# Gated cross-attention and LoRA block: the low part of the first gated tile ahead of the x statistics and the second gate

## The diff under test

Only orders change, in the parts that are written out for batches 0 and 1. VectorE does hct low of tile 0 and the group variance of batch 1 right after the group means, then x's statistics of batch 2 interleaved with the group scalars, then the second gate, and only then the scalars (variance, negated mean) of x. ScalarE makes hct high of tile 0 ahead of the high parts of ctx of batch 2. GpSimd does the group's rstd of batch 1 ahead of the rstd of x and of the residual sums.

```diff
@@ GpSimd
             last.then_inc(up_split, 1)
+            rstd_group(1)
             rstd_x(2, 0)
             rstd_x(2, 1)
             pool.wait_ge(tf_bias_ready, 1)
             residual_first()
-            rstd_group(1)
             ctx_low_pieces(2, 0)
             ctx_low_pieces(2, 1)
             add(0, 0)
@@ ScalarE
             exps(0, 0)
+            hct_high(0, 0)
             ctx_high(2, 0)
             ctx_high(2, 1)
             exps(0, 1)
-            hct_high(0, 0)
             x_center(2, 0)
             x_center(2, 1)
             x_scaled_high(2, 0)
@@ VectorE
             gate(0, 0)
             group_means(1)
+            hct_low(0, 0)
+            group_var(1)
             x_stat(2, 0)
+            group_scalars(1)
+            x_stat(2, 1)
+            gate(0, 1)
             x_scalars(2, 0)
             x_neg(2, 0)
-            x_stat(2, 1)
             x_scalars(2, 1)
             x_neg(2, 1)
-            gate(0, 1)
-            group_var(1)
-            hct_low(0, 0)
-            group_scalars(1)
             x_scaled_low(2, 0)
             x_scaled_low(2, 1)
             hct_low(0, 1)
```

## The computation

```python
def xattn(inp_q, ctx):                       # inp_q = layernorm(x)
    t, p, g = (einsum('oc,bcd->bod', W, v) for W, v in ((Wt, ctx), (Wp, inp_q), (Wg, ctx)))
    att = sum(pg * gg, axis=-1, keepdims=True)          # by group
    y = einsum('goi,bgid->bgod', Wzg, att * tg)
    return groupnorm(y) * gn_w + gn_b + ctx
def ffn(xf):                                 # xf = layernorm(x1)
    topk_p, topk_i = top_k(softmax(xf @ W_router.T), 2)
    combine = sum(one_hot(topk_i, 8) * (topk_p / sum(topk_p))[..., None], axis=1)
    h = einsum('nd,erd->ner', xf, A_stack) * combine[..., None]
    return xf @ W_base.T + b_base + einsum('ner,eor->no', h, B_stack) * 2.0
x1 = x + tanh(g_xattn[0]) * xattn(layernorm(x), ctx)
out = x1 + tanh(g_ffn[0]) * ffn(layernorm(x1))
```

## The kernel as it stood

| | before |
|---|---|
| median of 3 runs | 408.44 us (407.9 to 409.17) |
| the profiled execution | 406.07 us, span 404.3 us |
| TensorE matmul busy | 387.7 us, 96% |
| VectorE busy | 280.1 us, 69% |
| GpSimd busy | 177.2 us, 44% |
| ScalarE busy | 158.0 us, 39% |
| TensorE busy from 70 to 75 us | 0.46 of 5.00 us, granted clock 0.96 |
| TensorE busy from 75 to 80 us | 5.00 of 5.00 us, granted clock 0.69 |
| TensorE busy from 105 to 145 us | 40.00 of 40.00 us, granted clock 1.00 |

### Its profile

The page is one execution under the profiler, slowest core; times in us unless marked ns, Lnnn a source line. Parts: engine busy times, 40 slices in busy tenths (PEclk is TensorE's granted clock), DMA queues, the critical chain, the costliest instruction groups (busy, mean ns, idle before and its releaser), DMA issues.

```text
span 404.3 us, 6054 instructions
## 1 busy us (share of the span) xinstructions
PE 387.7 (96%) x2080; PEld 359.9 (89%) x2080; DVE 280.1 (69%) x704; ACT 158.0 (39%) x241; POOL 177.2 (44%) x109
## 2 busy tenths in 40 slices
PE   8999697699999999999999999999999999999996
PEld 7877596698999889998899989998899988998996
DVE  4999999998887189853898268871888535461801
ACT  4883752634514344044513335143440443043020
POOL 0378976919433446047151455344360470021601
PEclk9999899899999999999999999999999999999999
DMA  7991032016100700025000520007000110001102
GB/s 251 394 385 42 2 105 103 0 54 207 55 0 15 296 3 0 0 88 224 0 0 0 229 82 0 0 30 281 0 0 0 52 52 2 0 2 52 54 1 105
DMA packets 12095, 31.98 MB, mean 79 GB/s; under 512 B 1584, under 2 KB 5808, under 8 KB 12080
## 3 DMA queue, kind: packets, MB, share of 16 engines
q1 hardware_dynamic: 11664, 31.53, 20.9%
q10 hardware_dynamic: 416, 0.26, 0.2%
HBM read 23.40 MB, written 8.39 MB: 79 GB/s over the span
## 4 chain that ended last, share of the span: by engine, by line
PE 80%; DVE 14%; issue 2%; DMA 1%; SPq 1%; POOL 0%; ACT 0%; DVEq 0%; ACTq 0%
PE bank L1067 71%; PE bank L1192 6%; PE bank L1113 3%; DVE x_stats L736 2%; DMA x_first<-in_x 1%; DVE xs_lo L754 1%; DVE y_stats L795 1%; DVE late L762 1%; DVE x L850 1%; DVE w_sum L781 1%; DVE xt_lo L870 1%; DVE att_w L817 1%; DVE combine L900 1%; DVE top L897 1%; DVE x_stats L856 1%
## 5 line engine op out<-in xcount | busy, mean ns | idle before, releaser
L1067 PE MATMUL bank<-w_ext_hi,xt_hi 128*128 128x384 f32 (+1 forms) x384 | 132.2, 344 | 0.7 <-DVE xt_lo L870 0.7
L1067 PE MATMUL bank<-w_ext_lo,xt_hi 128*128 128x384 f32 (+1 forms) x384 | 130.0, 339 | 0.0
L1067 PE MATMUL bank<-w_ext_hi,xt_lo 128*128 128x384 f32 (+1 forms) x384 | 130.0, 339 | 0.0
L429 POOL TENSOR_TENSOR late<-late 128x1024 f32<-128x1024 f32 x15 | 36.5, 2434 | 86.1 <-ACT late L600 86.1
L1067 PEld LDWEIGHTS bank<-w_ext_hi,xt_hi 128*128 128x128 f32 x384 | 72.6, 189 | 1.5 <-DVE xt_lo L870 0.9
L1067 PEld LDWEIGHTS bank<-w_ext_hi,xt_lo 128*128 128x128 f32 x384 | 72.3, 188 | 0.3
L1067 PEld LDWEIGHTS bank<-w_ext_lo,xt_hi 128*128 128x128 f32 x384 | 72.2, 188 | 0.0
L789 DVE CUSTOM_DVE_ANT_0 xn<-bank,xn 128x512 f32<-128x512 f32 x24 | 16.6, 692 | 49.7 <-ACT xn L564 49.7
L406 POOL TENSOR_TENSOR cs_lo<-ctx_raw,cs_hi 128x1024 fp32r<-128x1024 f32 x10 | 30.9, 3106 | 18.4 <-ACT cs_hi L519 18.4
L600 ACT ACTIVATE late<-bank,fin_shift,fin_scale 128x384 f32<-128x384 f32 (+1 forms) x45 | 25.3, 632 | 33.2 <-PE bank L1192 33.2
L574 ACT ACTIVATE y<-x,x_neg_mean 128x1024 f32<-128x1024 f32 x16 | 18.5, 1154 | 45.4 <-DVE x_var L863 45.4
(11 more groups left out here) (145 smaller groups left out, 748.9 us busy)
## 6 DMA issues: line engine op xcount, KB each, us to landing
out<-late SPq DMA_DIRECT2D x15, 512.0 KB, 2.6
x_raw<-in_x SPq DMA_DIRECT2D x14, 512.0 KB, 4.1
ctx_raw<-in_ctx SPq DMA_DIRECT2D x14, 512.0 KB, 6.5
w_ext_raw<-in_w_ext_t SPq DMA_DIRECT2D x4, 768.0 KB, 12.9
w_ext_raw<-in_w_ext_t SPq DMA_DIRECT2D x2, 784.0 KB, 11.3
ctx_first<-in_ctx SPq DMA_DIRECT2D x2, 512.0 KB, 4.5
x_first<-in_x SPq DMA_DIRECT2D x2, 512.0 KB, 6.2
b_up_raw<-in_b_stack_t SPq DMA_DIRECT2D x1, 512.0 KB, 11.8
```

What stands on the lines that cost most here:

```text
L429: nc.gpsimd.tensor_tensor(fin, fin, resid[:, t, :], ALU.add).then_inc(added, 1)
L1067: last = nc.tensor.matmul(dst, w_at(weights[a], k), m_at(moving[c], k), start=(k == 0 and (a, c) == PARTS[0]), stop=(k == steps - 1 and (a ...
```

## Expected

From about 75 us TensorE was taken to bound the kernel, through its waits for operands; -4.8 + 5.0 + 2.1 gave some 2.3 us more, 410.6 us, range 407.0 to 412.4.

## On the chip

| | before | after |
|---|---|---|
| median | 408.06 us (407.9 to 409.17, 6 runs) | 410.38 us (409.34 to 410.7, 6 runs) |
| the profiled execution | 406.07 us, span 404.3 us | 409.34 us, span 407.5 us |

The account below looks back on a forecast made before the run.

Parts of the forecast that it names:

- The first wait goes: TensorE's opening wait of 4.76 us for the first gated tile's low part vanishes; that part can be ready near 66 us.
- The second gate and the group scalars run unheld while GpSimd is idle: On VectorE in the opening, both run while GpSimd is idle; gn_scale had taken 2.33 us beside cs_lo.
- The residual sums start near 72.8 us instead of 68.88: GpSimd's residual sums, behind x scalars that now follow the second gate, begin near 72.8 us and end near 77.5.
- The low parts of x and the ctx operations alternate: VectorE's two x low parts alternate with GpSimd's cs_lo, ending near 84.6 us; TensorE waits about 5.0 us.
- turn-taking: x's two low parts, 1.2 us each, alternate with GpSimd's cs_lo, 2.4 us apiece, and end near 84.6 us.
- finish of the second tile adds 2.1 us: GpSimd's first add, near 84.6 us, blocks the x1 sum; finish, freeing the next pair's banks, ends near 92.8: 2.1 us more.
- 5.0 + 2.1 against 4.76: The forecast's sum: second tile's wait 5.0 us plus finish 2.1, less the removed first wait; some 2.3 us more.

## Review

### Why the prediction was right, and where two of its terms were off

The main cause: the change, which moves the first gated tile's low part up in VectorE's list and the scalars of x behind the second gate, removes TensorE's wait of 4.76 us before the up products of the first gated tile, and gets one of 7.07 us before those of the second, 2.3 us more; the medians rose by 2.3 us, from 408.06 to 410.38. The second wait is long because the low parts of x of batch 2, which VectorE makes ahead of the second tile's low part, took 6.69 us instead of 2.47: GpSimd's tile operations on ctx and its first add held them, which means that each lasted until a GpSimd operation in front of it had ended. With these GpSimd operations cut to a sixteenth of their columns the low parts took 2.48 us, the wait was 3.2 us, and the kernel took 405.82 us beside 410.42 for the changed kernel and 408.52 for the kernel before, on the same chip. The kernel before was not run with these cuts, so that the change would pay if x's low parts weren't held is likely and not shown; in the trace of the kernel before, the only wait of TensorE that the profile lists between 66 and 120 us, the 4.76, is over before GpSimd's ctx operations begin at 74.95.

- *The first wait goes.* Right. The low part was ready at 67.4 us, and the up products followed the products before them without idle time at 70.82.
- *The second gate and the group scalars run unheld while GpSimd is idle.* Right: of the group scalars gn_scale took 0.14 us instead of 2.33, and of the second gate's operations top took 0.17 instead of 1.95 and combine 0.23 instead of 2.06. But VectorE was not what the next products needed: from the x scalars to x's low parts it then stood idle for 7.78 us, waiting for ScalarE, which waited for GpSimd's residual sums.
- *The residual sums start near 72.8 us instead of 68.88.* Right: 73.93, and the opening of that execution was 1.2 us later. It is a cause of its own: with the x scalars put back ahead of the second gate the sums started at 71.91, the wait was 4.4 us with another of 0.7, and the time 408.5 us, the same as before (ratio 0.998 to 1.002). So with the early low part and the early group scalars alone the kernel neither gains nor loses; what makes the whole change slower than that is the x scalars behind the second gate.
- *The low parts of x and the ctx operations alternate, and the second tile's low part ends near 84.9: a wait of 5.0 us.* Too small; it was 7.07. The step that failed is the turn-taking. x's first low part was taken to slip in between the two ctx operations. This is the first in the timeline of 81 to 84 us, and the second in the chain:

```profile
81.03 3.41 DVE L754 SCALAR_TENSOR_TENSOR xs_lo<-x,x_rstd,xs_hi 128x1024 fp32r<-128x1024 f32 x1 [7.78 <-ACT xs_hi L546]
```

```profile
84.36 3.35 DVE xs_lo L754
```

Half of the ctx pair's 4.72 us from 78.63 is 80.99: the second ctx operation had begun some 0.04 us earlier. The pair took as long as before (4.74), so it was the low part that waited, and it ended near 84.4. GpSimd's add was then waiting, went first, and the second low part ended at 87.7. This one turn more of GpSimd's, some 2.4 us, is about the 2.07 us by which the wait was longer than forecast.
- *Behind it, finish of the second tile adds 2.1 us before the second next pair.* Too large: in the kernel after TensorE started that pair 0.04 us after the pair before it, and finish had ended at 93.69, in time for 93.75. It was so only because, at the lower clock, the 21 products between the wait and that pair took 5.73 us, where they took 4.20 in the kernel before. The mechanism is there, hidden under the longer first wait: with the ctx operations cut, the x1 sum took 3.21 us beside the add, and the pair waited 3.3 us for finish; with the second ctx operation merely put off until x's low parts were made, the pair waited 3.9 us, for the store; with the add cut too, the x1 sum took 1.27 us and the pair didn't wait.

So the total, 5.0 + 2.1 against 4.76, was right to a tenth of a microsecond because the two errors have opposite signs: 7.07 + 0 against 4.76. (On the 408.44 us it started from, that sum gives 410.7; the 410.6 forecast is a little under it.) That closeness is luck in part; the direction and the mechanism are not. Both terms are the same GpSimd time, seen at two places, and the forecast split it wrongly.

The strongest rival reading was that the second tile is late by its own place at the end of ScalarE's and VectorE's lists. With its two parts moved ahead of x's, 5.5 us of waiting for the low part of x stood in the place of the 7.07, and the kernel took 409.01 us, still over the kernel before by 0.19% (0.06% to 0.33%). Its place is worth some 1.4 us, against 4.6 for GpSimd's ctx operations and first add.

What stays open: the profiles show one execution each, and with the ctx operations alone cut the waits of TensorE add to 6.5 us, 0.6 less than after, while the medians differ by 2.5 us (407.86 against 410.38). From the product that ends the opening to the same product of the next batch, that trace shows 55.8 us, 1.8 more than the kernel before (54.0) and only 0.3 and 1.4 less than the two traces of the changed kernel (56.1 and 57.2). The openings end up to 1.5 us apart from trace to trace, and the stretch at the lower clock isn't equally long: in two traces of the changed kernel the 24 products of the two next pairs took 5.8 us and 7.0 us. These may make up the rest; no run here separates them.

### What to carry to other kernels

A wait that is named after one tile can belong to the work queued ahead of it on the same engine: follow that engine's list back to what it last waited for, and ask what the reorder has delayed there. When VectorE and GpSimd both work on whole tiles, moving work out of one overlap can move it into another, and it counts only whether TensorE waits for what is held now. Where two operations contend, ask which starts first, and give the term a range of a full turn: here VectorE's operation came some 0.04 us behind GpSimd's and had to wait out 2.4 us. No run here shows the other order.

### What the runs showed of the hardware

Which VectorE operations GpSimd holds was seen sharply in the kernel before, beside the residual sums (68.88 to 73.57 us):

```profile
69.09 0.22 DVE L895 TENSOR_REDUCE rank<-beats 128x8 f32<-128x64 f32 x1
69.35 1.95 DVE L897 SCALAR_TENSOR_TENSOR top<-rank,prob 128x8 f32<-128x8 f32 x1
...
71.34 0.16 DVE L899 RECIPROCAL top_inv<-top_sum 128x1 f32<-128x1 f32 x1
71.54 2.06 DVE L900 TENSOR_SCALAR combine<-top,top_inv 128x8 f32<-128x8 f32 x1
```

Of VectorE's operations there, top with two inputs took 1.95 us and combine 2.06, while the reciprocal between them took 0.16 and the reduction that makes rank 0.22. Beside nothing, in the kernel after, top and combine took 0.17 and 0.23 us. The holding goes both ways: GpSimd's first add took 2.38 us in the kernel before, where it began ahead of the VectorE operation beside it, and 2.89 us after, where it met a low part of x already under way.

The Trainium skill, "SBUF — State Buffer", section "Who interferes with whom", says that a VectorE instruction with two inputs in SBUF contends with a GpSimd instruction that reads SBUF, that so does one in a two-port mode, that a reduction never does on this chip, and that the second to issue is blocked until the first has finished. These rows agree: 6.69 us against 2.48 for two operations with two inputs in SBUF (x's low parts), and 0.22 for the reduction. It also says that the order of issue decides, and the trace after agrees: x's first low part, issued at 81.03, ran ahead of the add of 83.75, and the add ahead of the second low part, which was issued when the first had ended.

The up products that followed the wait of 7.07 us took 2.93 us with the granted clock at 0.50, and the same nine took 1.42 us at 126.95 us with the clock at 1.00. So the wait of 7.07 us cost 1.5 us beyond its own length in these nine products alone. The kernel before paid nearly the same behind its 4.76 us, where the nine products took 2.80 us. Behind shorter waits both were seen: after 3.2 us with GpSimd's ctx operations and add cut the clock was 0.71 from 85 to 90 us and the nine took 2.90 us, and after 3.2 us with the ctx operations alone cut it was 1.00 and they took 1.50.
